# Edge counts per node taken straight into one column per node, in a two-layer graph network on one Trainium2 core

## The chip, the core and the metric

The program runs on 1 of the 8 cores of one Trainium2 chip, as one launch. The metric is the device time of one execution in microseconds. A core has a matrix engine (TensorE, PE in the profile, with its weight loads shown apart as PEld), a vector engine (VectorE, DVE), a scalar engine (ScalarE, ACT), GpSimd (POOL), and SyncE (SP), whose queue issues all DMAs of this kernel.

## The reference, cut to what matters

N = 625 nodes with D = 1024 features, 20,000 edges with 8 edge types. The first layer is a graph attention, the second a relational convolution with a gate; a residual and a layer norm follow each. The change concerns the second layer only, in it the division by `cnt`:

```python
def _rgcn(x, edge_index, edge_type, weight, root, bias):
    src, dst = (edge_index[0], edge_index[1])
    msgs = x[src]
    out = x @ root + bias
    for r in range(weight.shape[0]):                      # 8 relations
        mask = (edge_type == r).astype(x.dtype)
        sums = segment_sum(msgs * mask[:, None], dst, num_segments=n)
        cnt = segment_sum(mask, dst, num_segments=n)
        mean = sums / jnp.maximum(cnt, 1.0)[:, None]
        out = out + mean @ weight[r]
    return out

x = _layernorm(x + _L0_gnn_ref(x, W, a, src, dst))
# second layer: u = _rgcn(x, ...); z = [u, x] @ w_gate + b_gate; h = tanh(u) * z + x * (1 - z)
x = _layernorm(x + h)
```

## The kernel before, in words

Nodes are padded to 640 and cut into 5 tiles of 128 (NT = 5, the last has 113 rows); features into 8 blocks of 128 (KT = 8). The first part (to about 262 us) counts edges per (relation, source, destination) with one-hot matmuls into dense matrices, stores them in `C_dram`, and computes the attention layer, whose result is x1.

Then a loop on every engine works through the 8 relations, two to an iteration, so 4 iterations (`step_work`; i is the relation, odd its parity for the double buffers). Per relation PE does the following, in each of two halves of the output columns: `product`, the earlier relation's sums times its weights (or x1 times root in step 0), 8 blocks by 5 tiles by 3 matmuls of 512 columns (the numbers are split into a high and a low part, hence 3); then `aggregate`, 8 items of 10 matmuls of 320 or 306 columns, which form the sums of relation i from its count matrix `C_hi` and x1 (high and low). The items use PSUM banks 5, 6 and 7 in turn (bank 5 + (e + 1) % 3).

In the first half `aggregate` begins with item 0, the counts per destination, in bank 5. Its stationary operand is a slice of `pick_r`, two columns, one of ones and one of zeros; the moving one is a half row of `C_hi` with 320 columns. Over 5 source tiles and 2 halves this makes 10 matmuls (L1295), and a result of 2 partitions by 320 columns: the counts lie along the free dimension. DVE takes the maximum with 1 (`edge_counts`, L1000) into `space`, and SP carries it to `edges_dram` (L388) and back into `scale` with one node per partition (L393), where `add_u` inverts it at the start of the next relation (L992) and uses it as the factor per partition (L995).

What holds the order: each engine runs its own program in order, and semaphores tie them. `g_ready` counts PE's finished items, `g_drained` DVE's reads of them; PE waits for `g_drained` before it fills a bank again, so the item that follows in bank 5 (e = 2) waits for the read of item 0. `u_ready` and `u_drained` do the same for the product's banks 0 to 4. SP's queue carries the weight chunks (L319), the two steps of the counts, and the next count matrix (L335), in the order of `step_loads`. ScalarE splits off high parts (L513, L670), GpSimd and DVE low ones (L438, L1007).

PE's loop is opened at L1317 with `hint_back_edge=True`, by which the first instruction of each iteration announces the branch that closes it. The loops of the other engines are opened without it. A similar sum over rows with a column of ones is in the attention part, `row_sums` (L1158): there the 128x128 block is the stationary operand and `ones_r` with 2 columns the moving one.

Of the kernel before, what the change touches and what calls it, by code (L numbers as in the profile page):

```python
# [5 lines left out]
def gat_rgcn_kernel(nc, dst_cols, src_cols, type_cols, dst_units, xT, x, weights, a, bias, b_gate, counts_dram, out):  # L6
    f32 = mybir.dt.float32
    f32r = mybir.dt.float32r
# [4 lines left out]
    ALU = mybir.AluOpType  # L13
# [5 lines left out]
    P = 128  # L19
    KT = D // P  # L20
    NT = -(-N // P)
    NP = NT * P
    H2 = D // 2
    R = counts_dram.shape[0]
# [15 lines left out]
    SPLIT = NP // 2  # L40
# [11 lines left out]
    def rows(t):  # L52
        return P if t < NT - 1 else N - P * (NT - 1)

    C_dram = nc.dram_tensor("C_dram", (R, NT, P, NP), f32, kind="Internal").ap()
    edges_dram = nc.dram_tensor("edges_dram", (2, NP), f32, kind="Internal").ap()

    ctx = ExitStack()
    with ctx:
        def sem(name):  # L60
            return ctx.enter_context(nc.semaphore(name))

        def sb(name, shape, dt, where=ctx):
            return where.enter_context(nc.sbuf_tensor(name, shape, dt))
# [5 lines left out]
        w_lo = [sb(f"w_lo{b}", [P, H2], f32r) for b in range(RING)]  # L70
        ident_r = sb("ident", [P, P], f32r)
        ones_r = sb("ones_r", [P, P], f32r)
        pick_r = sb("pick_r", [P, 3], f32r)
        eps_col = sb("eps_col", [P, 1], f32)
        alr = sb("alr", [P, 2 * NT], f32)
        rowsum = sb("rowsum", [P, NT], f32)
# [1 line left out]
        scale = [sb(f"scale{b}", [P, NT], f32) for b in range(2)]  # L78
# [10 lines left out]
        table = sb("table", [P, NP], f16)  # L89
        ident = ident_r[:, :].bitcast(f32)  # L90
        ones = ones_r[:, :].bitcast(f32)
        pick = pick_r[:, :].bitcast(f32)

        with ExitStack() as first:
            xT_raw = sb("xT_raw", [P, KT, N], f32, first)
# [42 lines left out]
        with ExitStack() as late:  # L138
            with ExitStack() as agg:
                C_hi = sb("C_hi", [P, NT, NP], f32r, agg)  # L140
                space = sb("space", [P, NT * (D - NP)], f32, agg)
# [7 lines left out]
            u = sb("u", [P, NT, D], f32, late)  # L149
            z = sb("z", [P, NT, D], f32, late)  # L150
            x1_hi = sb("x1_hi", [P, NT, D], f32r, late)

        def edge_rows(b):
            return space[0:2, b * SPLIT:(b + 1) * SPLIT]

        g_parts = [m[:, :, :].rearrange("p a b -> p (a b)") for m in (M_hi[0], M_lo[0])]

# [5 lines left out]
        def bank(b, p=P, c0=0, c=H2):  # L163
            return ps[0:p, b * H2 + c0:b * H2 + c0 + c]
# [50 lines left out]
        u_drained = sem("u_drained")  # L215
# [27 lines left out]
        c_here = sem("c_here")  # L243
        g_ready = sem("g_ready")
        g_drained = sem("g_drained")
        edges_read = sem("edges_read")
        edges_stored = sem("edges_stored")
        edges_back = sem("edges_back")
        scale_ready = sem("scale_ready")
        sum_hi_done = sem("sum_hi_done")  # L250
        uT_ready = sem("uT_ready")
# [15 lines left out]
        SEG_U = 4  # L267
# [35 lines left out]
        PE_ENGINE, DVE_ENGINE = mybir.EngineType.PE, mybir.EngineType.DVE  # L303
# [10 lines left out]
        def _(sp):  # L314
# [63 lines left out]
            for k in range(RING):  # L378
                load_chunk(SEG_Z + 2, k)

            def step_loads(i, odd, last):
                for h in range(2):
                    n = 2 * i + SEG_U + h
                    for k in range(KT - RING):
                        load_chunk(n, k + RING, at=((i + 1) * D + (k + RING) * P, h * H2))
                    if h == 1:
                        sp.wait_ge(edges_read, i + 1)
                        sp.dma_start(edges_dram[1 - odd, :].rearrange("(b n) -> b n", b=2), edge_rows(1 - odd)).then_inc(edges_stored, 16)  # L388
                    for k in range(RING):
                        load_chunk(n + 1, k, at=((i + 1 + h) * D + k * P, (1 - h) * H2))  # L390
                sp.wait_ge(edges_stored, 16 * i + 16)
                sp.wait_ge(u_drained, 2 * NT * i + NT * (SEG_U + 1))
                sp.dma_start(scale[1 - odd][:, :], edges_dram[1 - odd, :].rearrange("(t p) -> p t", p=P),  # L393
                             allow_slow_non_contiguous=True).then_inc(edges_back, 16)
                if not last:
                    sp.wait_ge(g_ready, ITEMS * (i + 1))
                    load_counts(i + 1)

            with sp.Fori(0, R // 2 - 1) as j:
                for s in range(2):  # L400
                    step_loads(2 * j + s, s, False)
            step_loads(R - 2, 0, False)
            step_loads(R - 1, 1, True)
            for n in range(SEG_U + 2 * R, SEG_G):
                load_ahead(n)
            sp.wait_ge(xf_done, NT)
            for k in range(KT):
                r0, c0 = chunk_rows(SEG_G + 1, k)
# [331 lines left out]
        def _(dve):  # L740
# [7 lines left out]
            v = nc.vector  # L748
            dve.sem_inc(u_drained, NT)
            dve.sem_inc(g_drained, ITEMS)  # L750
            dve.sem_inc(edges_back, 16)
            v.memset(ones, 1.0)
            v.memset(pick[:, 0:3:2], 0.0)
            v.memset(pick[:, 1:2], 1.0)
            v.memset(zeros[:, :], 0.0)
            v.memset(eps_col[:, :], EPS)
            v.memset(mv[:, :, :], 1.0)
# [138 lines left out]
            for w in range(WINDOWS):  # L896
# [10 lines left out]
                if NT <= w < 3 * NT:  # L907
                    t, lr = divmod(w - NT, 2)
# [5 lines left out]
                if SPREAD <= w < AL_W:  # L914
                    a, b = [len(DRAINS) * n // (AL_W - SPREAD) for n in (w - SPREAD, w - SPREAD + 1)]
# [65 lines left out]
            for half in range(2):  # L981
                for t in range(NT):
                    r, c = slice(0, rows(t)), slice(half * H2, (half + 1) * H2)
# [3 lines left out]

            def add_u(i, odd, half, t):
                r = slice(0, rows(t))
                if t == 0 and half == 0:  # L990
                    dve.wait_ge(edges_back, 16 * i + 16)
                    v.reciprocal(scale[odd][:, :], scale[odd][:, :]).then_inc(scale_ready, 1)  # L992
                    dve.wait_ge(scale_ready, i + 1)
                dve.wait_ge(u_ready, 2 * NT * i + NT * (SEG_U + half) + t + 1)
                v.scalar_tensor_tensor(u[r, t, half * H2:(half + 1) * H2], bank(t, rows(t)), scale[odd][r, t:t + 1],  # L995
                                       u[r, t, half * H2:(half + 1) * H2], ALU.mult, ALU.add).then_inc(u_drained, 1)

            def edge_counts(i, odd):
                dve.wait_ge(g_ready, ITEMS * i + 1)
                v.tensor_scalar(edge_rows(1 - odd), bank(5, 2, c=SPLIT), 1.0, None, ALU.max).then_inc(g_drained, 1)  # L1000
                dve.wait_ge(g_drained, ITEMS * (i + 1) + 1)
                dve.sem_inc(edges_read, 1)

            def sum_low(i, odd, e):
                c0, cn = NCOL[e % 2]
# [4 lines left out]
            def step_work(i, odd):  # L1010
                for half in range(2):
                    add_u(i, odd, half, 0)
                    if half == 0:
                        edge_counts(i, odd)
                    for n in range(SUMS // 2):
                        sum_low(i, odd, half * SUMS // 2 + n)
                        if n < NT - 1:
                            add_u(i, odd, half, n + 1)

            with dve.Fori(0, R // 2) as j:  # L1020
                for s in range(2):
                    step_work(2 * j + s, s)
# [70 lines left out]
        def _(pe):  # L1093
            mm = nc.tensor.matmul
# [30 lines left out]
            for c in range(2):  # L1125
                last = mm(ps[0:WINDOWS, (4 + c) * H2:(4 + c) * H2 + SUB * UNITS], ones[0:UNITS, 0:WINDOWS],
                          unit_diag[:, c, :, :].rearrange("u s v -> u (s v)"), start=True, stop=True)
# [4 lines left out]
               start=True, stop=True).then_inc(lohi_turned, 1)  # L1132
# [47 lines left out]
            for w in range(WINDOWS):  # L1180
# [11 lines left out]
                for j in range(NT - 1):  # L1192
                    m = w - PER * (j + 1)
                    if 0 <= m < NT:
                        turn_counts(j, 0 if m < PART_A else 1, (m,))
                if w == AL_W + 1:
                    pe.wait_ge(diag_done, 1)
                    pe.wait_ge(u_drained, 3 * NT)
                    for c in range(2):
                        last = mm(bank(c, c=SPLIT), ones, diag[:, c * SPLIT:(c + 1) * SPLIT], start=True, stop=True)  # L1200
# [32 lines left out]
            for t in range(NT):  # L1233
# [9 lines left out]
                for half in range(2):  # L1243
                    for d in range(E if t < 3 else 0, NT):
                        last = att_h(t, d, half)
# [42 lines left out]
            def aggregate(i, half):  # L1288

                if half == 0:  # L1290
                    pe.wait_ge(c_here, 16 * i + 16)
                    pe.wait_ge(g_drained, ITEMS * (i + 1))
                    for m in range(NT):
                        for b in range(2):
                            last = mm(bank(5, 2, c=SPLIT), pick_r[:, 1 - b:3 - b], C_hi[:, m, b * SPLIT:(b + 1) * SPLIT],  # L1295
                                      start=m == 0 and b == 0, stop=m == NT - 1 and b == 1)
                    last.then_inc(g_ready, 1)
                for e in range(half * SUMS // 2, (half + 1) * SUMS // 2):
                    c0, cn = NCOL[e % 2]
                    f = slice(e // 2 * P, e // 2 * P + P)  # L1300
                    o = bank(5 + (e + 1) % GB, c=cn)
                    if e + 1 >= GB:
                        pe.wait_ge(g_drained, ITEMS * (i + 1) + e + 2 - GB)
                    for m in range(NT):
                        r = slice(0, rows(m))
                        mm(o, x1_hi[r, m, f], C_hi[r, m, c0:c0 + cn], start=m == 0, stop=False)  # L1306
                        last = mm(o, x1_lo[r, m, f], C_hi[r, m, c0:c0 + cn], start=False, stop=m == NT - 1)  # L1307
                    last.then_inc(g_ready, 1)
# [5 lines left out]
                            sums_before=ITEMS * i if half == 0 else None)  # L1314
                    aggregate(i, half)

            with nc.Fori(0, R // 2, engines=(PE_ENGINE,), hint_back_edge=True) as j:  # L1317
                for s in range(2):
                    step_work(2 * j + s, s)

# [13 lines left out]
            for kh, m in ((0, 0), (1, 1)):  # L1334
                n = SEG_G - 1 + kh
# [12 lines left out]
            for t in range(NT):  # L1348
                if t >= GB:
                    pe.wait_ge(u_drained, NT * SEG_G + t - GB + 1 + NT)  # L1350
                c = slice(t * P, t * P + rows(t))
                pieces = [(0, H2)] if t < NT - 1 else [(0, Q), (Q, H2)]
                for f0, f1 in pieces:
# [3 lines left out]
                    for k in range(KT):  # L1357
# [4 lines left out]
                        last = mm(o, M_hi[1][:, k, c], last_w(1, k)[:, f0:f1], start=False, stop=k == KT - 1)  # L1362
# [43 lines left out]
```

## Time and profile before

| | us |
|---|---|
| median of 3 runs | 1030.11 (1029.72 to 1031.06) |
| the profiled execution's own time | 1030.11 |
| its span (first to last instruction) | 1028.3 |
| PE busy | 995.2 (97%), 5294 matmuls |
| PEld busy | 836.1 (81%), 5294 weight loads |
| DVE busy | 331.6 (32%) |
| ACT busy | 280.1 (27%) |
| POOL busy | 253.4 (25%) |

The profiled execution is the median one; its span leaves out 1.8 us around the program. Matmuls are pipelined: a row's duration is longer than the distance to the next row's start, so what a matmul costs is read as the distance of starts. A line such as L1295 is a line of the kernel before.

### The profile page before, as it was taken

To read this page: it belongs to the slowest core of one execution; us is meant where nothing else is said; L and a number is where in the kernel's file an instruction comes from. 1 tells how busy PE (TensorE), PEld (TensorE's weight loads), DVE (VectorE), ACT (ScalarE), POOL (GpSimd) and SP (SyncE) were. 2 spreads that over 40 slices of the span, in tenths; PEclk is the share of its full clock that TensorE was granted. 3 is DMA by queue.
4 is the path that set the end of the run, shared out by engine and by line. 5 is a ranking of instruction groups with operands and counts; after the bars stand their busy time and mean duration, and the time that the engine had idled before them with its cause. 6 is when DMAs were issued, how large, how long until landed. Compare 5 with 4: busy or idle time off the path is not lost.

```text
span 1028.3 us, 14703 instructions
## 1 busy us (share of the span) xinstructions
PE 995.2 (97%) x5294; PEld 836.1 (81%) x5294; DVE 331.6 (32%) x710; ACT 280.1 (27%) x478; POOL 253.4 (25%) x196
## 2 busy tenths in 40 slices
PE   7899889999999999999999999999999999999995
PEld 5677667878888888888888888888888888888884
DVE  7876874451120220211211202202202202202375
ACT  4322443672121222222222222212212212212522
POOL 0000001018322132132132131231231231337620
PEclk9999999999999999999999999999999999999998
DMA  7223445344411321221231131141051051212302
GB/s 245 72 63 101 135 125 164 111 153 148 152 63 42 105 83 42 101 85 41 74 112 41 44 134 40 26 160 40 11 166 40 21 166 38 64 52 72 123 0 101
DMA packets 68875, 91.42 MB, mean 89 GB/s; under 512 B 9379, under 2 KB 35458, under 8 KB 68708
## 3 DMA queue, kind: packets, MB, share of 16 engines
q1 hardware_dynamic: 68836, 90.90, 27.5%
q8 instruction: 24, 0.39, 0.2%
q14 instruction: 15, 0.12, 0.0%
HBM read 75.19 MB, written 15.69 MB: 88 GB/s over the span
## 4 chain that ended last, share of the span: by engine, by line
PE 89%; DVE 5%; ACT 3%; issue 1%; DMA 1%; SPq 0%; DVEq 0%; POOL 0%; ACTq 0%
PE ps L1101 20%; PE ps L1102 20%; PE ps L1103 20%; PE ps L1307 9%; PE ps L1306 9%; PE ps L1175 6%; PE ps L1142 2%; PE ps L1295 1%; DVE ps L1043 1%; DVE ps L1042 1%; DVE oh_s L776 1%; DMA xT_raw<-xT 1%; PE ps L1150 1%; PE ps L1152 0%; PE ps L1151 0%
## 5 line engine op out<-in xcount | busy, mean ns | idle before, releaser
L438 POOL TENSOR_TENSOR w_lo<-w_raw,w_hi 128x512 fp32r<-128x512 f32 x168 | 216.6, 1293 | 727.2 <-ACT w_hi L513 554.2
L513 ACT CAST w_hi<-w_raw 128x512 fp32r<-128x512 f32 x184 | 114.6, 623 | 460.2 <-PE ps L1103 392.0
L1101 PE MATMUL ps<-w_hi,M_hi 128*128 128x512 f32 (+1 forms) x560 | 221.5, 396 | 8.5 <-DVE w_lo L770 6.8
L1102 PE MATMUL ps<-w_hi,M_lo 128*128 128x512 f32 (+1 forms) x560 | 219.1, 391 | 0.0
L1103 PE MATMUL ps<-w_lo,M_hi 128*128 128x512 f32 (+1 forms) x560 | 218.9, 391 | 0.0
L995 DVE SCALAR_TENSOR_TENSOR u<-ps,scale,u 128x512 f32<-128x512 f32 (+1 forms) x90 | 66.4, 745 | 416.3 <-PE ps L1103 416.3
L1306 PE MATMUL ps<-C_hi,x_hi 128*128 128x320 f32 (+3 forms) x640 | 184.4, 306 | 0.0
L1307 PE MATMUL ps<-C_hi,x_lo 128*128 128x320 f32 (+3 forms) x640 | 184.3, 306 | 0.0
L1101 PE MATMUL ps<-w_hi,M 128*128 128x512 f32 (+1 forms) x360 | 140.3, 390 | 0.0
L1103 PE MATMUL ps<-w_lo,M 128*128 128x512 f32 (+1 forms) x360 | 140.2, 390 | 0.0
L1102 PE MATMUL ps<-w_hi,M 128*128 128x512 f32 (+1 forms) x360 | 140.2, 389 | 0.0
L1101 PEld LDWEIGHTS ps<-w_hi,M_hi 128*128 128x128 f32 (+1 forms) x560 | 104.3, 186 | 32.9 <-DVE w_lo L770 7.1
L1103 PEld LDWEIGHTS ps<-w_lo,M_hi 128*128 128x128 f32 (+1 forms) x560 | 104.3, 186 | 23.9
L1102 PEld LDWEIGHTS ps<-w_hi,M_lo 128*128 128x128 f32 (+1 forms) x560 | 104.4, 186 | 22.4
L1306 PEld LDWEIGHTS ps<-C_hi,x_hi 128*128 128x128 f32 (+1 forms) x640 | 120.7, 189 | 0.9
L1307 PEld LDWEIGHTS ps<-C_hi,x_lo 128*128 128x128 f32 (+1 forms) x640 | 120.9, 189 | 0.3
L1103 PEld LDWEIGHTS ps<-w_lo,M 128*128 128x128 f32 (+1 forms) x360 | 66.7, 185 | 15.0
L1102 PEld LDWEIGHTS ps<-w_hi,M 128*128 128x128 f32 (+1 forms) x360 | 66.7, 185 | 14.8
L1101 PEld LDWEIGHTS ps<-w_hi,M 128*128 128x128 f32 (+1 forms) x360 | 66.7, 185 | 14.6
L893 DVE TENSOR_SCALAR hot<-table,key 128x640 bf16<-128x640 f16 x210 | 65.8, 381 | 24.8 <-PE ps L1175 21.2
L1175 PE MATMUL ps<-hot,oh_s 128*128 128x320 bf16 x420 | 64.9, 303 | 4.7 <-issue 2.3
L1175 PEld LDWEIGHTS ps<-hot,oh_s 128*128 x420 | 37.3, 98 | 20.7 <-issue 7.3
(154 smaller groups left out, 728.1 us busy)
## 6 DMA issues: line engine op xcount, KB each, us to landing
w_raw<-weights SPq DMA_DIRECT2D x184, 256.0 KB, 2.6
C_dram<-Cst SPq DMA_DIRECT2D x25, 512.0 KB, 6.0
C_hi<-C_dram SPq DMA_DIRECT2D x8, 1600.0 KB, 6.7
z<-b_gate SPq DMA_DIRECT2D x5, 512.0 KB, 9.6
u<-bias SPq DMA_DIRECT2D x5, 512.0 KB, 7.2
xT_raw<-xT SPq DMA_DIRECT2D x8, 312.5 KB, 7.8
u<-x SPq DMA_DIRECT2D x4, 512.0 KB, 5.1
last_raw<-weights SPq DMA_DIRECT2D x8, 256.0 KB, 5.3
```

The lines of the kernel that those rows point to most:

```text
L438: pool.tensor_tensor(w_lo[k % RING][:, :], w_raw[k % RING][:, :], w_hi[k % RING][:, :].bitcast(f32), ALU.subtract).then_inc(w_lo_done, 1)
L513: nc.scalar.copy(w_hi[k % RING][:, :], w_raw[k % RING][:, :]).then_inc(w_hi_done, 1)
L776: v.tensor_tensor(oh_s[:, t0 * P:t1 * P].rearrange("p (t a b) -> p t a b", a=P // 2, b=2), iota_s[:, :].rearrange("p (a b) -> p a b", b=2) ...
L893: v.tensor_scalar(hot[:, s * NP:(s + 1) * NP], table[:, :], float(WIN * w), key[:, ds(tile + s, 1)], ALU.add, ALU.is_equal).then_inc(built ...
L995: v.scalar_tensor_tensor(u[r, t, half * H2:(half + 1) * H2], bank(t, rows(t)), scale[odd][r, t:t + 1], u[r, t, half * H2:(half + 1) * H2], ...
L1101: mm(o, lhs_hi[:, k, c], w_hi[k % RING][:, :], start=opens, stop=False)
L1102: mm(o, lhs_lo[:, k, c], w_hi[k % RING][:, :], start=False, stop=False)
L1103: last = mm(o, lhs_hi[:, k, c], w_lo[k % RING][:, :], start=False, stop=closes_)
L1142: last = mm(bank(turn_bank(j, part), c0=(m - m0) * P, c=P), Cst[j % 2][:, m, r, :], ident_r[:, :], start=r == 0, stop=r == R - 1)
L1175: last = mm(bank(5 + c, c=SPLIT), oh_s[:, ds(edge + s * P, P)], hot[:, s * NP + c * SPLIT:s * NP + (c + 1) * SPLIT], start=False, stop=Fal ...
L1306: mm(o, x1_hi[r, m, f], C_hi[r, m, c0:c0 + cn], start=m == 0, stop=False)
L1307: last = mm(o, x1_lo[r, m, f], C_hi[r, m, c0:c0 + cn], start=False, stop=m == NT - 1)
```

## The change

The counts are computed by 25 matmuls instead of 10: for each of the 5 tiles of destinations t and each source tile m, a 128x128 block of `C_hi` is the stationary operand and 2 columns of `ones_r` the moving one. The result has one node per partition, 2 columns to a tile, in bank 5. DVE takes the maximum with 1 straight into `scale` and inverts it at once (`invert`). The path over DRAM, its two DMAs per relation, its buffers, waits and `pick_r` are gone. `add_u` no longer inverts; a preset of the semaphore replaces the first inversion. PE's loop is opened by `pe.Fori` without `hint_back_edge`.

```diff
-            def step_loads(i, odd, last):
+            def step_loads(i, last):
 ...
-                    if h == 1:
-                        sp.wait_ge(edges_read, i + 1)
-                        sp.dma_start(edges_dram[1 - odd, :].rearrange("(b n) -> b n", b=2), edge_rows(1 - odd)).then_inc(edges_stored, 16)
 ...
-                sp.wait_ge(edges_stored, 16 * i + 16)
-                sp.wait_ge(u_drained, 2 * NT * i + NT * (SEG_U + 1))
-                sp.dma_start(scale[1 - odd][:, :], edges_dram[1 - odd, :].rearrange("(t p) -> p t", p=P),
-                             allow_slow_non_contiguous=True).then_inc(edges_back, 16)
 ...
-            dve.sem_inc(edges_back, 16)
             v.memset(ones, 1.0)
-            v.memset(pick[:, 0:3:2], 0.0)
-            v.memset(pick[:, 1:2], 1.0)
 ...
-                if t == 0 and half == 0:
-                    dve.wait_ge(edges_back, 16 * i + 16)
-                    v.reciprocal(scale[odd][:, :], scale[odd][:, :]).then_inc(scale_ready, 1)
+                if t == 0 and half == 0 and not (isinstance(i, int) and i == 0):
                     dve.wait_ge(scale_ready, i + 1)
 ...
-            def edge_counts(i, odd):
+            def invert(i, odd):
                 dve.wait_ge(g_ready, ITEMS * i + 1)
-                v.tensor_scalar(edge_rows(1 - odd), bank(5, 2, c=SPLIT), 1.0, None, ALU.max).then_inc(g_drained, 1)
+                v.tensor_scalar(scale[1 - odd][:, :], bank(5, c=2 * NT).rearrange("p (t c) -> p t c", c=2)[:, :, 0],
+                                1.0, None, ALU.max).then_inc(g_drained, 1)
                 dve.wait_ge(g_drained, ITEMS * (i + 1) + 1)
-                dve.sem_inc(edges_read, 1)
+                v.reciprocal(scale[1 - odd][:, :], scale[1 - odd][:, :]).then_inc(scale_ready, 1)
 ...
+            dve.sem_inc(scale_ready, 1)
             with dve.Fori(0, R // 2) as j:
 ...
-                    for m in range(NT):
-                        for b in range(2):
-                            last = mm(bank(5, 2, c=SPLIT), pick_r[:, 1 - b:3 - b], C_hi[:, m, b * SPLIT:(b + 1) * SPLIT],
-                                      start=m == 0 and b == 0, stop=m == NT - 1 and b == 1)
+                    for t in range(NT):
+                        for m in range(NT):
+                            last = mm(bank(5, c0=2 * t, c=2), C_hi[:, m, t * P:(t + 1) * P], ones_r[:, 0:2],
+                                      start=m == 0, stop=m == NT - 1)
                     last.then_inc(g_ready, 1)
 ...
-            with nc.Fori(0, R // 2, engines=(PE_ENGINE,), hint_back_edge=True) as j:
+            with pe.Fori(0, R // 2) as j:
                 for s in range(2):
                     step_work(2 * j + s, s)
```

How this moves instructions is shown at three places. The first is PE, at the start of `aggregate` in the first relation of an iteration; a row with MATMUL stands for a weight load and a matmul. Before:

```order
L1102 MATMUL ps<-w_hi,M_lo 113x512
L1103 MATMUL ps<-w_lo,M_hi 113x512
L1291 ISA
L1292 ISA
L1295 MATMUL ps<-C_hi,pick_r 2x320 x10
L1306 MATMUL ps<-C_hi,x_hi 128x320
L1307 MATMUL ps<-C_hi,x_lo 128x320
```

And in the changed kernel, whose lines have other numbers (L1276 is the new pass):

```order
L1083 MATMUL ps<-w_hi,M_lo 113x512
L1084 MATMUL ps<-w_lo,M_hi 113x512
L1272 ISA
L1273 ISA
L1276 MATMUL ps<-ones_r,C_hi 128x2 x25
L1287 MATMUL ps<-C_hi,x_hi 128x320
L1288 MATMUL ps<-C_hi,x_lo 128x320
```

Ten matmuls of 320 columns became 25 of 2 columns; what stands around them is the same.

The second is PE at the head of its loop. Before:

```order
L1102 MATMUL ps<-w_hi,M_lo 113x512
L1103 MATMUL ps<-w_lo,M_hi 113x512
L1317 UNCONDITIONAL_BRANCH
L1317 BRANCH_PREFETCH_HINT
L1317 ISA
L1256 ISA
```

The same place in the changed kernel:

```order
L1083 MATMUL ps<-w_hi,M_lo 113x512
L1084 MATMUL ps<-w_lo,M_hi 113x512
L1298 UNCONDITIONAL_BRANCH
L1298 ISA
L1237 ISA
L1240 ISA
```

The hint is gone. Between this place and the branch that closes the loop there stood 820 matmuls, each with its weight load, and 103 instructions of the sequencer, 1743 in all; now there stand 850 matmuls and 102 others, 1802 in all. The number of PE's instructions ahead of the loop is the same in both.

The third is DVE at the head of its loop, from the first `add_u` to the first `sum_low`. Before:

```order
L1020 ISA
L992 RECIPROCAL scale<-scale 128x5
L993 REGISTER_ALU
L994 ISA
L995 SCALAR_TENSOR_TENSOR u<-ps,scale,u 128x512
L999 ISA
L1000 TENSOR_SCALAR space<-ps 2x320
L1001 ISA
L1006 REGISTER_ALU
L1007 TENSOR_TENSOR M<-ps,M 128x320
```

And in the changed kernel:

```order
L1001 ISA
L973 ISA
L974 SCALAR_TENSOR_TENSOR u<-ps,scale,u 128x512
L978 ISA
L979 TENSOR_SCALAR scale<-ps 128x5
L981 ISA
L982 RECIPROCAL scale<-scale 128x5
L986 ISA
L987 TENSOR_TENSOR M<-ps,M 128x320
```

The inversion moved from ahead of `add_u` to behind the read of the counts, and the read writes 128 partitions by 5 instead of 2 by 320.

## Rows read from the trace of the kernel before

**Rows 1.** The page: span, busy time by engine, chain that ended last, queue q8.
```profile
span 1028.3 us, 14703 instructions
...
PE 995.2 (97%) x5294; PEld 836.1 (81%) x5294; DVE 331.6 (32%) x710; ACT 280.1 (27%) x478; POOL 253.4 (25%) x196
...
q8 instruction: 24, 0.39, 0.2%
...
PE 89%; DVE 5%; ACT 3%; issue 1%; DMA 1%; SPq 0%; DVEq 0%; POOL 0%; ACTq 0%
```

**Rows 2.** Busy time by stage: window, PE, PEld, DVE, ACT, POOL, granted clock, DMA share, GB/s.
```profile
266.00:900.00 634.00, 634.00 (x3287) 547.57 (x3286) 123.20 (x227) 134.15 (x256) 167.89 (x131) 1.00 0.22 73
```

**Rows 3.** The chain of waits between 262 and 900 us, by line.
```profile
by line: PE ps L1102 23.3%; PE ps L1103 23.2%; PE ps L1101 23.2%; PE ps L1306 14.3%; PE ps L1307 14.3%; PE ps L1295 1.8%
```

**Rows 4.** Line L1295: engine, operation, count, duration min/median/max, first and last start.
```profile
L1295 PEld LDWEIGHTS ps<-C_hi,pick_r x80: 83/83/84, 297.4 to 851.5; 128*2 128x2 f32 x80
L1295 PE MATMUL ps<-C_hi,pick_r x80: 306/308/312, 297.6 to 851.6; 128*2 128x320 f32 x80
```

**Rows 5.** Timeline of PE around the counts of the first relation: start, duration, what.
```profile
297.40 0.39 PE L1103 MATMUL ps<-w_lo,M_hi 128*113 128x512 f32 x1
297.63 1.62 PE L1295 MATMUL ps<-C_hi,pick_r 128*2 128x320 f32 x10
299.09 0.31 PE L1306 MATMUL ps<-C_hi,x_hi 128*128 128x320 f32 x1
299.24 0.30 PE L1307 MATMUL ps<-C_hi,x_lo 128*128 128x320 f32 x1
```

**Rows 6.** Timeline of PE around one of the five passes of row_sums.
```profile
183.06 0.39 PE L1152 MATMUL ps<-M,M_hi 128*128 128x512 f32 x1
183.28 0.17 PE L1158 MATMUL ps<-ones_r,M_hi 128*128 128x2 f32 x1
183.31 0.25 PE L1158 MATMUL ps<-ones_r,M_lo 128*128 128x2 f32 x1
183.42 0.25 PE L1158 MATMUL ps<-ones_r,M_hi 128*128 128x2 f32 x1
...
184.21 0.25 PE L1158 MATMUL ps<-ones_r,M_lo 128*128 128x2 f32 x1
184.32 0.48 PE L1150 MATMUL ps<-M,M_hi 128*128 128x512 f32 x1
184.63 0.40 PE L1151 MATMUL ps<-M,M_lo 128*128 128x512 f32 x1
```

**Rows 7.** DMA queues of four stretches: 262:402, then 424:899.6, 899.6:901.5 and 901.5:1028 us.
```profile
q1 hardware_dynamic: 6207, 10.54, 22.6%
q8 instruction: 6, 0.10, 0.3%
q14 instruction: 4, 0.03, 0.1%
...
q1 hardware_dynamic: 22296, 36.08, 23.3%
...
q8 instruction: 1, 0.02, 4.7%
...
q8 instruction: 4, 0.07, 0.2%
```

**Rows 8.** Lines L1317 and L1259 (PE's sequencer), around the first back edge.
```profile
L1317 PEldq COMPARE_BRANCH  x1: 248/248/248, 425.8 to 425.8; - x1
L1317 PEldq BRANCH_PREFETCH_HINT  x1: 36/36/36, 426.1 to 426.1; - x1
...
L1259 PEldq ALU_OP  x2: 32/34/36, 426.6 to 426.7; - x2
```

**Rows 9.** Timeline of weight loads there: the last of one iteration, the first of the next.
```profile
428.01 0.19 PEld L1307 LDWEIGHTS ps<-C_hi,x_lo 113*128 113x128 f32 x1
428.16 0.19 PEld L1101 LDWEIGHTS ps<-w_hi,M_hi 128*128 128x128 f32 x1
```

**Rows 10.** DMA issues over the loop: operation, count, KB each, median us to landing.
```profile
C_hi<-C_dram SPq DMA_DIRECT2D x8, 1600.0 KB, 6.7
...
last_raw<-weights SPq DMA_DIRECT2D x8, 256.0 KB, 5.3
...
scale<-edges_dram SPq DMA_DIRECT2D x8, 2.5 KB, 2.3
```

**Rows 11.** Lines L1000 and L992 on DVE.
```profile
L1000 DVE TENSOR_SCALAR space<-ps x8: 478/478/479, 299.3 to 852.0; 2x320 f32<-2x320 f32 x8
...
L992 DVE RECIPROCAL scale<-scale x9: 178/182/191, 271.2 to 903.1; 128x5 f32<-128x5 f32 x9
```

**Rows 12.** Busy time by stage, columns as in rows 2, around the drop of PE's clock.
```profile
37.40:40.90 3.50, 0.49 (x5) 0.33 (x6) 2.95 (x7) 2.24 (x5) 0.00 (x0) 0.99 0.11 28
40.90:44.30 3.40, 3.40 (x14) 2.29 (x13) 3.35 (x10) 1.00 (x2) 0.00 (x0) 0.50 0.35 125
...
150.00:153.00 3.00, 3.00 (x24) 2.59 (x23) 1.20 (x5) 0.00 (x0) 0.00 (x0) 1.00 1.00 280
...
182.80:184.60 1.80, 1.80 (x14) 1.68 (x13) 0.70 (x1) 0.00 (x0) 0.00 (x0) 1.00 0.99 286
```

More of the change, by code:

```diff
@@ L55, in gat_rgcn_kernel @@
     C_dram = nc.dram_tensor("C_dram", (R, NT, P, NP), f32, kind="Internal").ap()
-    edges_dram = nc.dram_tensor("edges_dram", (2, NP), f32, kind="Internal").ap()
     ctx = ExitStack()
@@ L72, in gat_rgcn_kernel @@
         ones_r = sb("ones_r", [P, P], f32r)
-        pick_r = sb("pick_r", [P, 3], f32r)
         eps_col = sb("eps_col", [P, 1], f32)
@@ L91, in gat_rgcn_kernel @@
         ones = ones_r[:, :].bitcast(f32)
-        pick = pick_r[:, :].bitcast(f32)
         with ExitStack() as first:
@@ L151, in gat_rgcn_kernel @@
             x1_hi = sb("x1_hi", [P, NT, D], f32r, late)
-        def edge_rows(b):
-            return space[0:2, b * SPLIT:(b + 1) * SPLIT]
         g_parts = [m[:, :, :].rearrange("p a b -> p (a b)") for m in (M_hi[0], M_lo[0])]
@@ L245, in gat_rgcn_kernel @@
         g_drained = sem("g_drained")
-        edges_read = sem("edges_read")
-        edges_stored = sem("edges_stored")
-        edges_back = sem("edges_back")
         scale_ready = sem("scale_ready")
@@ L400, in _ @@
                 for s in range(2):
-                    step_loads(2 * j + s, s, False)
-            step_loads(R - 2, 0, False)
-            step_loads(R - 1, 1, True)
+                    step_loads(2 * j + s, False)
+            step_loads(R - 2, False)
+            step_loads(R - 1, True)
             for n in range(SEG_U + 2 * R, SEG_G):
@@ L1013, in step_work @@
                     if half == 0:
-                        edge_counts(i, odd)
+                        invert(i, odd)
                     for n in range(SUMS // 2):
```

## The prediction

> **What bounds the kernel now.** I read the page first: PE is busy 97% of the span and makes 89% of the chain that ended last; DVE, ACT and POOL are each busy about a third or less [rows 1]. Then the busy time by stage: in the loop over relations, 266 to 900 us, PE is busy 634.00 of 634.00 us at a granted clock of 1.00 [rows 2]. Then the chain of waits over the same stretch: it is PE alone, five lines of the two kinds of products and, with 1.8%, L1295, the counts that are changed here [rows 3]. No other engine and no DMA stands in it. So inside the loop one rule prices everything: what changes the length of PE's stream counts in full, eight times over; what changes DVE, SP or the DMA engines counts nothing unless it makes PE wait, since PE waits for nothing today.
>
> PE's durations overlap, so a pass is priced by the distance of starts, not by the 308 ns of a row [rows 4].
>
> **The count pass on PE.** Before, the ten matmuls run from 297.63 to the next item's start at 299.09: 1.46 us, or 0.146 each [rows 5]. Their weight loads of two columns take 83 ns and are covered [rows 4]. The new form, a 128x128 stationary block in the same number format against two columns of ones, is in the trace: row_sums. There the ten matmuls run from 183.28 to 184.32. The first pair starts 0.03 apart, because the second block was loaded under a 512-column matmul; from then on the starts are (184.32 - 183.31) / 9 = 0.112 us apart [rows 6]. With two columns there is nothing to load a block under, so the weight load is the bound. The next 512-column matmul then takes 0.31 until its successor instead of about 0.23 (the distance 183.06 to 183.28), 0.08 more [rows 6]; before a 320-column successor, at 0.15 a matmul [rows 5], it could be up to 0.16. I take 0.10.
>
> New pass: 0.03 + 24 x 0.112 + 0.10 = 2.82 us. Difference: 2.82 - 1.46 = 1.36 us a relation, and 8 x 1.36 = 10.9 us. From the pitch alone (0.111 to 0.115) and the two ends of the last term the sum is 10.5 to 12 us. In row_sums two successive matmuls add to the same two columns of PSUM and are no further apart than two that change columns, so five in a row on one pair, as here, cost nothing more.
>
> The Trainium skill, "TensorE: Matmul & The Clock Gate", section "Back-to-back issue gap", gives about 81 ns for each 128-column matmul in a stream of weight loads and matmuls. By that the pass would take 2.0 us and the change would cost about 4.7 us. The trace's 112 ns in this number format stands against it, and the sum above goes by the trace.
>
> **DVE.** The read of the counts took 0.48 us and the inversion 0.18 [rows 11]. The new read is 128 partitions by 5, the inversion's size, so about 0.18 to 0.48. Both are now in a row behind a wait for the pass and a wait for DVE's own write; queued behind them is sum_low of item 1, for which PE waits only when it fills that bank again. PE needs bank 5 back for item e = 2, after two items of ten matmuls at about 0.145, a pitch of [rows 5]: 2.9 us from the end of the counts. Read and inversion end at most about 1 us after them. Cost 0; without this cover the sum would be 8 x 0.7 = 5.6 us. The inversion leaves the head of add_u, where it stood while PE was in the product; gain 0, as PE waited for nothing there. Two memsets at the start are also 0: the chain does not hold them.
>
> **SP and DMA.** Two issues and two waits per relation leave SP's queue, which reached PE nowhere in the loop [rows 3]. The 2.5 KB transfer back took 2.3 us to land [rows 10] and was wanted a relation later. Gain 0. The next count matrix and the weight chunks go out no later than before.
>
> **PE's loop.** This is the term that no row shows directly. The sequencer ran through the closing branch at 425.8 and reached the head at 426.1, the last register operation ahead of the first weight load at 426.7 [rows 8]. That load itself started at 428.16 [rows 9]. So the sequencer is 428.16 - 426.7 = some 1.4 us ahead of the engine, and the branch costs nothing as long as the head is at hand. Is it? Queue q8 carries 16 KB instruction packets, 24 with 0.39 MB in all [rows 1], over some 6,200 of PE's instructions, so one per 260 or so. Six arrive in the first pass (262 to 402 us), none in 424 to 899.6 although the loop is gone through three more times, one within 2 us of the loop's end at 899.5, four more later [rows 7]. Two readings follow. PE holds the seven blocks of its 1743 instructions and the one behind them, eight in all, without fetching again; and the block behind is entered right after the loop's last instruction, since entering a block is what sends for the next. Now the loop has 1802 instructions, 59 more, behind a head that has not moved. Its last 50 or so stand in that eighth block, and entering it sends for a ninth. If the store holds eight, the ninth takes the place of the first, where the head is, and each of three back edges waits for a fetch, now without a hint.
>
> Price of that: a fetch takes about what the smallest transfer needs to land, 2.3 us [rows 10], in place of the 0.3 us between branch and head. The first load would be ready at 425.83 + 2.3 + 0.6 = 428.7 against 428.16: 0.6 us late, three times 1.8 us. Bounds: 0 (it lands within the lead, or nothing is fetched) and, with the 5.3 us that the slowest chunks of 256 KB need [rows 10], 3 x 3.6 = 10.8 us. I take 1.8, by the nearest row. The refetch of the other blocks runs under 23 us of work each.
>
> The Trainium skill, "Runtime: NRT & Kernel Launch", section "Instruction fetch mechanics", says that PE's instruction store is 128 KiB, 2048 instructions, filled in blocks of 256. Read as plain capacity that makes 1802 fit and the term 0. The same section calls it only two lines, and says that a taken branch outside the current two pages forces a fetch. By that the loop before would have fetched at its three back edges too; the trace shows none.
>
> **Sum.** The profiled execution's own time is 1030.11 us, which is also the median. 1030.1 + 10.9 + 1.8 = 1042.8 us, 1.2% slower. A measurement of this kernel can tell about 0.2% (2.1 us) from no change.
>
> **Rivals.**
> 1. The loop stays resident, or the fetch lands within the lead: 1030.1 + 10.9 = 1041.0 us. For it: eight blocks were held without a fetch, and nothing shows that eight is the limit. Against it: nothing shows a ninth either, and the loop now reaches one.
> 2. The missed head costs more than a small transfer: at 5.3 us it gives 1030.1 + 10.9 + 10.8 = 1051.8 us, between 1045 and 1052 for what lies between. For it: without the hint nothing starts before the branch. Against it: the q8 packets move 16 KB, little.
> 3. The clock falls. It fell once, to 0.50 for 3.4 us, after a stretch in which PE was busy 0.49 of 3.50 us [rows 12]. Should 2.8 us of two-column matmuls count as idle, each pass would lose up to 3.4 x 0.5 = 1.7 us, 8 x 1.7 = 13.6, together 1054.6 us at most. Against it: around the ten matmuls of row_sums the clock stayed at 1.00 [rows 12], though these took only 1.0 us at a time.
> 4. Not slower. The weight loads of C_hi run under one another, and the matmuls follow at the 0.03 us of the first pair in row_sums [rows 6]. Then the pass takes 25 x 0.03 + 0.10 = 0.85 us, 0.61 less than now, and the kernel 1030.1 - 4.9 = 1025.2 us. It decides once the pitch is under 1.46 / 25 = 0.058 us. Against it: 0.112 in all but the first pair of each pass.
> 5. The exposed path is DVE's: if PE waited for bank 5, the 5.6 us above would come on top, 1048.4 us. Against it: 2.9 us of cover for 1 us.
>
> **How the numbers follow.** Forecast (a fetch at each back edge, little of it exposed, 1041.5 to 1045): 0.47. Rival 1: 0.33, under 2 us from the forecast. Rival 2: 0.09. Rival 3: 0.05. Rival 4: 0.02. Rival 5: 0.02. Smaller gains elsewhere: 0.02. The range of 1039.5 to 1047.0 us holds the forecast, rival 1 with the lower end of the pass (10.5, less a run's spread of 0.7), and the nearer half of rival 2; that leaves out somewhat over 1 in 10. Faster by over 0.2%: 0.02. Within 0.2% (up to 1032.2): 0.02. Slower: 0.96.
>
> **What would show it.** In the profile of the changed kernel: the 200 new matmuls in eight passes of 2.7 to 2.9 us from the first to the next item; starts 0.112 apart; PE busy without a gap between these passes, with no wait for DVE. For the loop: q8 packets during the second to fourth passes (about 8 in each, close to 48 in all) and gaps of PE of about 0.6 us at three places some 160 us apart; 24 packets and no gaps would be rival 1. A PE row waiting for the read of the counts would be rival 5, a granted clock of 0.50 behind a pass rival 3. I am wrong if the passes are under 1.5 us, or if the total is explained by gaps at the back edges rather than by the passes.

## The result, and the profile after

| | before | changed |
|---|---|---|
| median | 1030.01 us (4 runs) | 1060.11 us (1056.87 to 1063.91, 4 runs) |
| ratio of the times | 1 | 1.0315 (95% interval 1.0281 to 1.0349) |
| profiled execution | 1030.11 us, span 1028.3 | 1058.46 us, span 1056.7 |

The change makes the kernel 3.1% slower, where 1.2% was forecast; 1060.1 us lies outside the range of 1039.5 to 1047.0. The ratio is not the quotient of the two medians in the table (1.029): the record holds 37 runs of the changed kernel, from 1055.80 to 1068.29 us, and their mean lies 3.1% above that of the kernel before. So the changed kernel also spreads more from run to run than the one before (1029.72 to 1031.06), and its profiled execution, at 1058.46 us, is one of the quicker ones.

The page of the changed kernel, answering to [rows 1]:

```profile
span 1056.7 us, 14898 instructions
...
PE 1019.6 (96%) x5414; PEld 857.9 (81%) x5414; DVE 329.4 (31%) x707; ACT 279.8 (26%) x478; POOL 253.8 (24%) x196
...
q8 instruction: 51, 0.84, 0.3%
...
PE 89%; DVE 5%; ACT 3%; issue 1%; DMA 1%; SPq 0%; DVEq 0%; POOL 0%; ACTq 0%
```

PE is still the bound, with 24 us more busy time, and queue q8 carried 51 instruction packets instead of 24. PE in the loop, as in [rows 2], and the waits of PE (who waited for whom, us in total, times, longest):

```profile
266.00:932.00 666.00, 661.92 (x3432) 573.62 (x3431) 122.36 (x229) 134.71 (x258) 168.98 (x132) 0.99 0.22 70
...
PE ps L1082 <- DVE M_lo L987: 4.1, 3, 1.4
```

The loop is no longer gapless: 4.1 us are idle, in three places. The timeline of PE at the second count pass (the answer to [rows 5]) and at the first of those places:

```profile
379.72 0.39 PE L1082 MATMUL ps<-w_hi,M 128*113 128x512 f32 x1
379.96 0.40 PE L1083 MATMUL ps<-w_hi,M 128*113 128x512 f32 x1
380.19 0.40 PE L1084 MATMUL ps<-w_lo,M 128*113 128x512 f32 x1
380.43 2.85 PE L1276 MATMUL ps<-ones_r,C_hi 128*128 128x2 f32 x25
383.13 0.40 PE L1287 MATMUL ps<-C_hi,x_hi 128*128 128x320 f32 x1
383.37 0.31 PE L1288 MATMUL ps<-C_hi,x_lo 128*128 128x320 f32 x1
...
434.06 0.30 PE L1288 MATMUL ps<-C_hi,x_lo 113*128 113x306 f32 x1
435.73 0.49 PE L1082 MATMUL ps<-w_hi,M_hi 128*128 128x512 f32 x1 [1.37 <-DVE M_lo L987]
```

A pass takes 383.13 - 380.43 = 2.70 us, and the first matmul behind it 0.24 instead of 0.15. At the back edge (the branch from the end of PE's loop to its head) 1.67 us pass between two starts that otherwise lie 0.14 apart. The named releaser, DVE's M_lo, is only the last semaphore this profile knows of; the sequencer's own rows say what it was (count, duration min/median/max), against [rows 8]:

```profile
L1298 PEldq COMPARE_BRANCH  x4: 83/3591/3622, 431.7 to 927.4; - x4
```

Three of the four closing branches, those that are taken, last 3.6 us instead of 0.2. And the granted clock by stretch, columns as in [rows 2]:

```profile
300.30:303.70 3.40, 3.40 (x15) 3.40 (x15) 0.35 (x2) 0.00 (x0) 0.00 (x0) 0.50 0.23 80
709.90:716.70 6.80, 6.80 (x29) 6.80 (x29) 1.50 (x4) 0.52 (x2) 0.02 (x1) 0.50 0.12 39
877.20:880.50 3.30, 3.30 (x14) 3.30 (x14) 0.36 (x2) 0.16 (x1) 0.00 (x0) 0.50 0.29 79
303.80:380.00 76.20, 76.20 (x390) 65.52 (x389) 14.51 (x26) 16.08 (x31) 19.29 (x15) 1.00 0.22 71
```

Behind the first, sixth and eighth pass the clock stood at half, 1.2 GHz, behind the sixth twice as long; behind the others it stayed at 2.4 GHz. PE is shown as fully busy in these stretches, so busy time alone would not have told.

One more cost has no wait, no gap and no clock to show it. Product matmuls of the odd relations, whose weights come from `M` (the buffer M1), start at 379.72, 379.96 and 380.19: more than 0.227 apart. On average over all the starts in the trace they are 233.3 ns apart, where the kernel before has 227.2; those from M_hi and M_lo stayed at 227.3.

### The profile page after: what moved, and what is told of

Read it like the earlier page. It is cut to its first block, busy times and chain, and to the rows that moved or that the text cites. A ratio compares the mean times of both kernels' runs of the same rounds, so it can differ in the third digit from the quotient of the medians.

```text
span 1056.7 us, 14898 instructions
## 1 busy us (share of the span) xinstructions
PE 1019.6 (96%) x5414; PEld 857.9 (81%) x5414; DVE 329.4 (31%) x707; ACT 279.8 (26%) x478; POOL 253.8 (24%) x196
## 4 chain that ended last, share of the span: by engine, by line
PE 89%; DVE 5%; ACT 3%; issue 1%; DMA 1%; SPq 0%; DVEq 0%; POOL 0%; ACTq 0%
PE ps L1082 20%; PE ps L1084 19%; PE ps L1083 19%; PE ps L1287 9%; PE ps L1288 9%; PE ps L1156 5%; PE ps L1276 2%; PE ps L1123 2%; DVE ps L1024 1%; DMA xT_raw<-xT 1%; DVE ps L1023 1%; DVE oh_s L757 1%; PE ps L1131 1%; PE ps L1133 0%; PE ps L1132 0%
## 5 line engine op out<-in xcount | busy, mean ns | idle before, releaser
L1287 PE MATMUL ps<-C_hi,x_hi 128*128 128x320 f32 (+3 forms) x640 | 189.2, 313 | 0.0
L1288 PE MATMUL ps<-C_hi,x_lo 128*128 128x320 f32 (+3 forms) x640 | 187.9, 311 | 0.0
L1083 PE MATMUL ps<-w_hi,M 128*128 128x512 f32 (+1 forms) x360 | 142.4, 396 | 0.0
L1082 PE MATMUL ps<-w_hi,M 128*128 128x512 f32 (+1 forms) x360 | 142.1, 395 | 0.0
L1287 PEld LDWEIGHTS ps<-C_hi,x_hi 128*128 128x128 f32 (+1 forms) x640 | 124.2, 194 | 0.4
L1288 PEld LDWEIGHTS ps<-C_hi,x_lo 128*128 128x128 f32 (+1 forms) x640 | 124.1, 194 | 0.4
```

Source lines behind the costliest of these rows:

```text
L1082: mm(o, lhs_hi[:, k, c], w_hi[k % RING][:, :], start=opens, stop=False)
L1083: mm(o, lhs_lo[:, k, c], w_hi[k % RING][:, :], start=False, stop=False)
```

## The experiments

**e1: the moved buffers put back**, on the changed kernel.

```diff
         ones_r = sb("ones_r", [P, P], f32r)
+        sb("pad", [P, 8], f32)
```

Measured: 1055.82 us (4 runs), ratio to before 1.0238 (1.0192 to 1.0283); profiled 1053.61. M1's products are 227.2 ns apart on average. Two stretches of PE's timeline, first of the changed kernel, then of e1:

```profile
369.93 0.39 PE L1082 MATMUL ps<-w_hi,M 128*128 128x512 f32 x1
370.16 0.40 PE L1083 MATMUL ps<-w_hi,M 128*128 128x512 f32 x1
370.39 0.40 PE L1084 MATMUL ps<-w_lo,M 128*128 128x512 f32 x1
370.63 0.39 PE L1082 MATMUL ps<-w_hi,M 128*128 128x512 f32 x1
370.86 0.40 PE L1083 MATMUL ps<-w_hi,M 128*128 128x512 f32 x1
```

```profile
369.83 0.39 PE L1085 MATMUL ps<-w_lo,M 128*128 128x512 f32 x1
370.06 0.39 PE L1083 MATMUL ps<-w_hi,M 128*128 128x512 f32 x1
370.29 0.39 PE L1084 MATMUL ps<-w_hi,M 128*128 128x512 f32 x1
370.51 0.39 PE L1085 MATMUL ps<-w_lo,M 128*128 128x512 f32 x1
370.74 0.39 PE L1083 MATMUL ps<-w_hi,M 128*128 128x512 f32 x1
```

Four distances make 0.93 us in the one and 0.91 in the other. The pace is that of theory A, and the gaps and the clock's drops stayed. The median came out 2.8 us above the 1053 expected. The profiled execution is 4.8 us quicker than the changed kernel's and not 7; its clock dropped five times in the loop and not four, which takes 1.5 us of the difference back.

**e2: the same shift given to the kernel before.** The edit is e1's, on the kernel before, where it moves M1 off its multiple of 64.

> The kernel before with 32 unused bytes per partition behind ones_r: M1 moves to 32 bytes beyond a multiple of 64; nothing else differs. Theory A (address): M1's products go from 227 to 234 ns and the kernel gets 6 to 8 us slower, 1036 to 1038, with no gap at a back edge and 24 packets on q8. Theory B: no change, 1030.

Measured: 1036.13 us (10 runs), ratio 1.0047 (1.0030 to 1.0065); M1's products 232.7 ns apart, all others as before, no gap, no drop of the clock in the loop. About 1,200 matmuls of 512 columns (960 in the loop, 216 in the last products) times 5.5 ns is 6.5 us; measured 5.7 by the medians and 6.2 by the profiled executions. So 32 unused bytes cost 6 us, and the cause is where M1 stands. C_hi and x1 moved too, and the 320-column matmuls kept their pace.

**e3: only the hint taken away from the kernel before.**

```diff
-            with nc.Fori(0, R // 2, engines=(PE_ENGINE,), hint_back_edge=True) as j:
+            with pe.Fori(0, R // 2) as j:
```

> The kernel before with PE's loop opened without the hint, 1742 instructions, nothing else changed. Theory A (the loop costs nothing at its back edges because seven blocks and the one behind them stay in store): no change, 1030.0, 24 packets on q8. Theory B (it is the missing hint that costs at the back edges): gaps of 1.6 us at three back edges, 1035.

Measured: 1035.14 us (10 runs), ratio 1.0046 (1.0028 to 1.0065). This is theory B, and my theory of the prediction falls: the loop has one instruction less than before and still fetches itself anew. The sequencer's branches, the timeline at the first back edge, q8's packets in two stretches (424 to 904 us, then 420 to 425.2), and last, of the kernel before, all its DMA packets in 420 to 425.2:

```profile
L1317 PEldq COMPARE_BRANCH  x4: 83/3668/3782, 425.3 to 904.2; - x4
...
427.58 0.30 PE L1307 MATMUL ps<-C_hi,x_lo 113*128 113x306 f32 x1
429.43 0.49 PE L1101 MATMUL ps<-w_hi,M_hi 128*128 128x512 f32 x1 [1.55 <-DVE M_lo L1007]
...
q8 instruction: 27, 0.44, 0.4%
...
q8 instruction: 1, 0.02, 1.3%
...
DMA packets 0, 0.00 MB, mean 0 GB/s; under 512 B 0, under 2 KB 0, under 8 KB 0
```

27 packets in three further passes, nine each. And one arrives just before the branch at 425.3, where the kernel before has none: without the hint, the block behind the loop is sent for.

**e4: the hint given back to the changed kernel** (the reverse of that edit).

> The changed kernel with the hint back at the head of PE's loop, 1803 instructions. Theory A (the ninth block takes the head's place; the hint sends for it early and so hides the fetch): about 51 packets on q8 as without it, the gaps of 1.6 us at the three back edges gone, 4 to 5 us less than the changed kernel, near 1055. Theory B (the hint does nothing once the block is lost, since the sequential fetch comes after it): gaps and time as in the changed kernel, near 1060.

Measured: 1061.7 us (4 runs), ratio 1.0303 (1.0261 to 1.0345). Its branches, q8 over the whole span, and the loop by stage:

```profile
L1298 PEldq COMPARE_BRANCH  x4: 80/220/248, 434.3 to 929.7; - x4
...
q8 instruction: 24, 0.39, 0.2%
...
266.00:932.00 666.00, 666.00 (x3420) 578.97 (x3419) 121.94 (x228) 134.19 (x257) 168.44 (x132) 0.98 0.22 69
```

The gaps are gone, as theory A had it, but so are the refetches, which neither theory had: with the hint, a loop of 1803 instructions fetches nothing. With the hint neither length refetches, and without it both do (e3 and the changed kernel), so the 59 added instructions play no part. The time did not fall, though (near 1055 was expected), since the granted clock over the loop is 0.98 instead of 0.99: nine stretches of 3.4 us at half speed where the changed kernel's profile had four. Five more at 1.55 us are 7.7 us, against 4.9 saved; 2.8 us more, measured 2.3 (1060.78 against 1058.46). A median of this kernel alone could not have told what the hint is worth.

**e5: no hint, but the head of the loop at the start of an instruction block.**

```diff
-            with nc.Fori(0, R // 2, engines=(PE_ENGINE,), hint_back_edge=True) as j:
+            with nc.Fori(0, R // 2, engines=(PE_ENGINE,), head_slot={PE_ENGINE: 0}) as j:
```

> The kernel before without the hint, but with the head of PE's loop placed at the start of an instruction block, so that its 1742 instructions stand in seven blocks instead of eight; nothing else changed. Theory A (without the hint, entering a block sends for the next in order; PE's store holds eight; a loop in eight blocks loses its head to the ninth, a loop in seven does not): 24 packets on q8, no gaps, 1030 to 1031. Theory B (without the hint every back edge fetches anew, wherever the loop stands): about 51 packets, three gaps of 1.6 to 1.8 us, 1035 as in the kernel before without the hint.

Measured: 1030.05 us (10 runs), ratio 1.0006 (0.9993 to 1.0020). Its branches, and q8 over the whole span:

```profile
L1317 PEldq COMPARE_BRANCH  x5: 76/209/316, 266.4 to 899.4; - x5
...
q8 instruction: 25, 0.41, 0.2%
```

Theory A, with 25 packets where it had 24; the loop is now entered by a jump, the fifth branch, at 266.4, and the one packet more was not followed up. The same 1742 instructions without a hint cost nothing once their head stands at a block's start, which puts them in seven blocks, and 5 us as they stood before, in eight. That restores half of my model, with the roles exchanged. The reading that fits all of e3, e4 and e5 is that PE's store holds eight blocks here, that a loop in eight survives only if the ninth is not sent for, and that the hint keeps it from being sent for. The numbers of blocks are worked out from the packets (nine to a pass where the loop refetches, one of them the block behind it); a loop of another length, or a head elsewhere in its block, was not tried.

**e6: both side effects undone**, e1's padding and e4's hint on the changed kernel.

> The changed kernel with the 32 bytes of padding and with the hint: both side effects undone, the 25 matmuls in a row kept. Theory A (the parts add up): 24 packets, no gaps, 227 ns for M1's products, passes of 2.71 + 0.09 us; left over the kernel before are 10.7 us of passes and 1.6 us for each drop of the clock behind a pass, 5 to 9 drops: 1049 to 1055. Theory B (the clock's drops came with the refetches or with the wider pitch): no drops, 1041.

Measured: 1052.84 us (5 runs), ratio 1.0211 (1.0194 to 1.0228). No gap, 24 packets, 227.2 ns. Behind each of the eight passes the clock dropped; here the first of these drops and the rest of its relation:

```profile
305.90:309.20 3.30, 3.30 (x15) 3.30 (x14) 1.15 (x2) 0.42 (x1) 0.00 (x0) 0.50 0.19 71
309.30:386.00 76.70, 76.70 (x401) 66.66 (x399) 13.36 (x24) 16.27 (x31) 20.19 (x16) 1.00 0.23 74
```

A relation takes 81.83 us here, 80.29 in e1 where its clock held, 78.95 in the kernel before. So a pass costs 1.34 us more than before and a drop 1.54, and 8 x (1.34 + 1.54) = 23.0 us against 22.6 measured: theory A. The profiled execution, at 1057.77 us the slowest of the five, has one more drop ahead of the loop, from 179.6 to 186.3 us, in a part that is the same in all these kernels.

**e7: the same 25 matmuls, five at a time.**

```diff
                     for t in range(NT):
 ...
                         product_item(k, t, lhs_hi, lhs_lo, open_ and k == 0, close and k == KT - 1)
+                        if counts_of is not None and k == KT - 1:
+                            if t == 0:
+                                pe.wait_ge(c_here, 16 * counts_of + 16)
+                            count_tile(t)
```

Here `count_tile(t)` holds the five matmuls of tile t, and `counts_of` is the relation, passed in for the first half alone. The old place in `aggregate` is left out, and with it its wait for `g_drained`, at which PE lost no time in e6.

> The kernel of e6 with the 25 matmuls split into five groups of five, each behind a tile of the last weight block of the product (between 0.68 us of 512-column matmuls), in place of one row of 25. Same matmuls, same result. Theory A (the clock drops because PE moves almost nothing for 2.8 us at a stretch): no drops within the loop, the groups cost 0.56 us each, 10.7 us in all, 1041. Theory B (the drops have another cause, such as the number of small matmuls or of weight loads): drops as in e6, 1049 to 1055.

Measured: 1041.47 us (4 runs), ratio 1.0117 (1.0098 to 1.0137). The timeline of PE, and the loop by stage:

```profile
294.67 0.39 PE L1085 MATMUL ps<-w_lo,M_hi 128*128 128x512 f32 x1
294.90 0.61 PE L1236 MATMUL ps<-ones_r,C_hi 128*128 128x2 f32 x5
295.38 0.48 PE L1083 MATMUL ps<-w_hi,M_hi 128*128 128x512 f32 x1
295.69 0.39 PE L1084 MATMUL ps<-w_hi,M_lo 128*128 128x512 f32 x1
...
266.00:900.00 634.00, 634.00 (x3335) 552.84 (x3334) 115.84 (x217) 130.87 (x249) 166.85 (x131) 1.00 0.23 72
```

The clock stays at 1.00 through the loop, with the same number of small matmuls and weight loads; only their being in one row of 2.7 us is gone. This is theory A, and 11.4 us less than e6. What is left over the kernel before, 11.2 us, is the passes: the price that the prediction's sum put at 10.9.

**e8: the addition over source tiles moved to DVE.** On top of e6:

```diff
+            def fold(i):
+                dve.wait_ge(c_here, 16 * i + 16)
+                with nc.allow_low_precision(reason="whole numbers below 2048"):
+                    v.tensor_reduce(space[:, 0:NP], C_hi[:, :, :].bitcast(f32).rearrange("p m n -> p n m"), X, ALU.add)\
+                     .then_inc(folded, 1)
 ...
-                    pe.wait_ge(c_here, 16 * i + 16)
+                    pe.wait_ge(folded, i + 1)
                     pe.wait_ge(g_drained, ITEMS * (i + 1))
                     for t in range(NT):
-                        for m in range(NT):
-                            last = mm(bank(5, c0=2 * t, c=2), C_hi[:, m, t * P:(t + 1) * P], ones_r[:, 0:2],
-                                      start=m == 0, stop=m == NT - 1)
+                        last = mm(bank(5, c0=2 * t, c=2), space[:, t * P:(t + 1) * P], ones_r[:, 0:2], start=True, stop=True)
```

> The kernel of e6, but DVE first adds the five source tiles of the count matrix into one of 128 x 640, while PE is in the product and DVE idle; PE then needs 5 matmuls of 2 columns for the counts instead of 25. Theory A (the pass is priced by its weight loads, and DVE has the room): a pass of 0.03 + 4 x 0.112 + 0.09 = 0.57 us against 1.46 in the kernel before, no drops of the clock, 8 x 0.89 = 7.1 us less than before: 1023. Theory B (the addition, some 3.5 us on DVE, makes PE or the splitting of the weights on GpSimd wait): PE gaps in the first half of each relation, 1030 or more.

Measured: 1022.79 us (5 runs), ratio 0.9939 (0.9921 to 0.9958): faster than both kernels. The pass on PE, and the addition on DVE:

```profile
297.46 0.61 PE L1284 MATMUL ps<-ones_r,space 128*128 128x2 f32 x5
297.93 0.39 PE L1294 MATMUL ps<-C_hi,x_hi 128*128 128x320 f32 x1
298.16 0.31 PE L1295 MATMUL ps<-C_hi,x_lo 128*128 128x320 f32 x1
...
L982 DVE TENSOR_REDUCE space<-C_hi x8: 5941/5998/6009, 271.1 to 823.7; 128x640 fp32r<-128x3200 f32 x8
```

The pass is 0.47 us, and the matmul behind it takes 0.08 longer; 0.55 instead of 1.46 is 0.9 us a relation and 7.3 in all, against 7.4 measured. The addition takes 6.0 us instead of the 3.5 that I had put down, and hides all the same: PE has no gap in the loop.

## Why the prediction was wrong, point by point

- **The bound** held: PE's stream in the loop sets the time, and all four terms lie in it, but for 1.3 us in the last products.
- **The count pass** held: starts 0.112 apart (the mean within the 25 is 0.111, clock drops included), the matmul behind it at 0.24, 1.34 us a relation against the 1.36 of the sum. e7 measured it with the other terms removed: 11.2 us against 10.9.
- **DVE** held: the new read took 0.165 us, a little under the 0.18 to 0.48 given, and PE never waited for bank 5. **SP and DMA** held: 16 small DMAs and their waits less on SP's queue moved nothing.
- **PE's loop: mechanism wrong in one step, size too small.** The step that failed is "the block behind is entered right after the loop's last instruction, since entering a block is what sends for the next". I had read the missing q8 packet before the branch as a loop that ends at a block's end. By the packets, the loop before already stood in eight blocks, and the hint kept the ninth from being sent for. So the growth by 59 instructions, on which I rested the term, has no part (e3, e4), and the line that I had named only as "now without a hint" has the whole of it (e3, e5). The size: a missed head holds the branch for 3.6 us, 3.3 more than with the block at hand. I had 2.0 more, by the 2.3 us of a small transfer [rows 10]; of it 1.6 us reach the engine instead of 0.6. Together 4.9 us, not 1.8.
- **The clock** was rival 3 and had 0.05. I weighed it by ten matmuls in 1.0 us, in which it held [rows 12], and gave too little to the pass being 2.7 times as long. Per drop I had 1.7 us; 1.54 was measured. The case of a drop behind each pass, priced at 13.6 us, is e6 (8 x 1.54 = 12.3). In the changed kernel's profile four stretches made 6.2 us. Their number differs from run to run, and that is the spread of this kernel: of its 37 runs the quickest has a granted clock of 0.991 over the whole span and the slowest, 12.5 us later, one of 0.977; at 1.7 us of clock lost in a stretch that is eight or nine stretches more, some 13 us by my estimate. The reading that the clock fell once in the kernel before was not quite right either: it fell again at 1020.5 us, when PE had nothing left to do.
- **The freed buffer was not in the sum at all.** I priced `pick_r` by its two memsets and not by what stands behind it. 32 bytes moved M1, and about 1,200 matmuls went from 227 to 233 ns: 7.1 us in the profiled execution, 5.8 of them in the loop.
- The sum as measured, profiled executions: 10.7 + 4.9 + 6.2 + 7.1 = 28.9 us against 28.35. The prediction had 10.9 + 1.8; what it missed is the 7.1 of the buffer, the 6.2 of the clock and 3.1 of the back edges. The half microsecond left over lies outside the stretch that follows, and was not traced further. From the first count pass to the last it closes to within 0.1 us: seven relations take 576.65 us instead of 552.67, which is 23.98, and 7 x 1.34 + 7 x 0.73 + 3 x 1.62 + 3 x 1.55 = 24.0.
- The Trainium skill, "Runtime: NRT & Kernel Launch", section "Instruction fetch mechanics", was cited with 2048 instructions for PE, in blocks of 256. That agrees with e5 (seven blocks and one behind are kept, 25 packets in all). Its plain reading, that 1802 fit and cost nothing, was rival 1, and it fails: eight blocks fit only as long as no ninth is sent for.

## What to carry to other kernels

A change to an engine that is never idle has to be read for what it does to the whole stream: the loop construct that it reopens, the addresses behind a buffer that it frees, and the stretch of many small matmuls that it puts in a row, besides the instructions that it swaps. A long PE loop should be checked for the duration of its taken branches and for the count of instruction packets, and a buffer that feeds weight loads for whether it still starts where it did modulo 64 bytes. A matmul of two columns with a 128x128 weight block cost 0.112 us here, three quarters of one with 320 columns, so an engine with idle time should add up first what PE would otherwise add up by more of them.

## What the runs showed of the hardware that I had not expected

- A weight buffer of 4-byte elements that starts 32 bytes off a multiple of 64 made 512-column matmuls follow at 232.7 to 233.3 ns instead of 227.2 (e1, e2). Matmuls of 320 columns, whose weights had moved likewise, kept their pace. The two-column passes, whose weights in C_hi had moved likewise, took 2.7 us with the shift and without it, at 0.112 us a matmul (changed kernel and e1), so the load alone does not explain it; what does take the 6 ns was not separated. No shift but 32 bytes was tried.
- Without the hint a taken branch of PE lasted 3.6 to 3.8 us, and nine instruction packets were fetched in each further pass; with the hint, or with the loop in seven blocks, 0.2 us and none (e3, e4, e5).
- The granted clock fell to half for 3.4 us while PE showed no idle time, behind rows of 25 two-column matmuls (2.7 us), and not behind groups of five (e6, e7). It fell behind eight passes of eight in e6 and three of eight in the changed kernel's profile. At which length between five and 25 it begins was not tried.
- DVE's reduction over five strided planes, 128 x 3200 elements, took 6.0 us (e8).
